# Expert part by twos of pairs, splits of tokens on VectorE, the last pair's copy out of a bank of its own

## The chip, the cores and the metric

One Trainium2 chip, one core. The metric is the device time of one execution in microseconds; of several executions the median counts.

## What is computed

x has 32 images of 64 channels and 16x16 positions, that is 256 tokens of 64 channels per image. A gate from the square root of the channels' covariance scales the normalised x and is added to it. Then the tokens go through a mixture of 8 experts (each 64 to 128 to 64 with a gelu), of which each image takes two, chosen by the mean over its tokens. Cut to that second part:

```python
x = x + conv_ref(ln_c(x), ...)              # gate from a matrix square root, per image
t = to_tokens(x)                            # 32 x 256 x 64
t = t + ffn_ref(ln_t(t), ...)

# ffn_ref(x):
logits = mean(x, axis=1) @ Wr + br          # one row per image
w = softmax(softmax(logits) * scale)        # scale from the loads of all experts
top_w, top_i = top_k(w, 2); top_w = softmax(top_w)
h = gelu(einsum('nd,edf->enf', x, W1) + b1)
y = einsum('enf,efd->end', h, W2) + b2
out = einsum('ne,end->nd', w_dense, y)      # the two experts of each image
out = layer_norm(out + x, gamma, beta)
```

## The kernel before

Two images make a pair and fill the 128 partitions (2 x 64 channels); there are 16 pairs, 8 half groups of two pairs, 4 groups. Each engine's program is written out by hand, and semaphores alone order the engines; within an engine the order is that of the code. Before the expert part, lists of steps interleave the layer norms and the matrix square roots of the four groups.

**The way into the routing.** For each half group j, POOL takes a power (`inverse_root`), VectorE normalises (`normalise`), TensorE turns the tokens to channels (`turn_back`), and ScalarE copies each pair out of the bank with a sum over its tokens (`copy_sum`: one ACTIVATE and one read of the accumulator a pair). `split_high` (ScalarE) and `split_low` (VectorE) write each half group as the sum of two 16-bit parts, and SyncE moves these with four DMAs a half group to `tl_split`. Of the 8 half groups, `LATE = 2` are split in the expert part, the others earlier. When all 16 sums are there, `sums_apart` (the mask, `r_mask`) begins the routing: a chain of some twenty small steps over VectorE, TensorE and ScalarE that ends with `b2_mix`. `keep_busy` puts products on TensorE that nobody reads, among them ten just ahead of the routing's logits.

**The expert part.** It goes pair by pair. For pair i:
- `hidden` (TensorE, L535): eight 16-bit matmuls of 256 columns into one of two places of two banks each; each matmul's weights are picked by a register that holds the expert's number, read from memory once for two pairs.
- `gelu` (ScalarE, L722): four activations of 128x256.
- `scale_w2` (POOL, L793): four 128x64 multiplications by the routing weights, in two slots.
- `mix` (TensorE, L581): four 32-bit matmuls (eight in the profile, two passes each) into one bank, `ps_y`.
- `add_residual` (VectorE, L1049) makes z; `turn_z` (TensorE, L591) turns it with two transposes; `square_z` (ScalarE, L731); `variance_z` (VectorE, L1056); `inverse_root_z` (POOL, L802), a power of 128x4; `normalise_z` (VectorE, L1060); `turn_out` (TensorE, L601), two transposes into one bank, `ps_zc`; `finish` (VectorE, L1067); and a store by SyncE.

TensorE's order is hidden(i), mix(i-1), turn_out(i-4), turn_z(i-2), for i from 1 on; the last pairs come without the parts that are done. VectorE and ScalarE run pairs 4 to 13 in a hardware loop of two pairs a turn, POOL and TensorE are written out. hidden(i) waits for gelu(i-2), as it takes its place; mix(i) waits for the residual of i-1, which reads the one bank.

Of the kernel before, what the change touches and what calls it, by code (L numbers as in the profile page):

```python
# [34 lines left out]
LATE = 2  # L35
# [4 lines left out]
DEPTH = 4  # L40
# [26 lines left out]
def build(nc, x, consts_in, smalls_in, w1_in, w2_in, out):  # L67
# [11 lines left out]
    with ctx:  # L79
# [79 lines left out]
        w2_s = sb("w2_s", [128, 2, 2, TOPK, C])  # L159
        h_s = sb("h_s", [128, 2, 2, TOPK, TOK])  # L160
        z_s = sb("z_s", [128, 2, TOK])
        zq_s = sb("zq_s", [128, 2, 4, C + 1])
        zv_s = sb("zv_s", [128, 2, 4])
        zr_s = sb("zr_s", [128, 2, 4])
        zn_s = sb("zn_s", [128, 2, 2, 128])
# [15 lines left out]

        ps_log = bank(7)[0:BATCH, 0:E]
# [56 lines left out]
        s_tl = sem("tokens_copied")  # L239
        s_x1b = sem("beta_added")  # L240
# [43 lines left out]
        def place(n, j):  # L284

            return bank(j ^ n)
# [18 lines left out]
        def of_pair(a, i):  # L305

            if isinstance(i, int):
                return a[:, i:i + 1] if len(a.shape) == 2 else a[:, i, :]
            return a[:, bass.ds(i, 1)] if len(a.shape) == 2 else a[:, bass.ds(i, 1), :].rearrange("q p t -> q (p t)")

        def follows(i, n):

            return not isinstance(i, int) or i >= n

        def run(step, i, r):

            if not isinstance(i, int) or 0 <= i < PAIRS:
                step(i, r)

        def over_pairs(engine, turn):  # L320

            last = PAIRS - 2
            for i in range(DEPTH):
                turn(i, i % 2)
            with engine.Fori(DEPTH, last, 2) as i:
                for r in range(2):
                    turn(i + r, r)
            for i in range(last, PAIRS + DEPTH):
                turn(i, i % 2)

# [6 lines left out]
        def _(sp):  # L337
# [16 lines left out]
            for i in range(PAIRS):  # L354
                sp.wait_ge(s_o, i + 1)
                sp.dma_start(out_cm[:, i, :], xs[:, i, :]).then_inc(s_out, 16)
            sp.wait_ge(s_out, 16 * PAIRS)
# [3 lines left out]
        def _(pe):  # L361
# [211 lines left out]
            def mix(i, r):  # L573

                pe.wait_ge(s_gelu, i + 1)
                pe.wait_ge(s_w2s, i + 1)
                if follows(i, 1):
                    pe.wait_ge(s_z, i)
                for k in range(TOPK):
                    for b in range(2):  # L580
                        mm = nc.tensor.matmul(ps_y[b * C:(b + 1) * C, :], w2_s[:, r, b, k, :], h_s[:, r, b, k, :],  # L581
                                              start=(k == 0), stop=(k == TOPK - 1))
                mm.then_inc(s_y, 1)

            def turn_z(i, r):

                pe.wait_ge(s_z, i + 1)
                if follows(i, 2):
                    pe.wait_ge(s_zn, i - 1)
                for h in range(2):  # L590
                    mm = nc.tensor.transpose(ps_zt[r][:, h * HALF:(h + 1) * HALF], z_s[:, r, h * HALF:(h + 1) * HALF],  # L591
                                             const("ident"))
                mm.then_inc(s_zt, 1)

            def turn_out(i, r):

                pe.wait_ge(s_zn, i + 1)
                if follows(i, 1):
                    pe.wait_ge(s_o, i)
                for h in range(2):  # L600
                    mm = nc.tensor.transpose(ps_zc[:, h * HALF:(h + 1) * HALF], zn_s[:, r, h, :], const("ident"))  # L601
                mm.then_inc(s_zc, 1)

            pe.wait_ge(s_rv, routed("b2_mix"))

            for i in range(1, PAIRS + DEPTH):
                r = i % 2
                if 2 <= i < PAIRS:
                    hidden(i, numbers)
                run(mix, i - 1, 1 - r)  # L610
                if i % 2 and i + 1 < PAIRS:
                    numbers = expert_numbers(ON_PE, (i + 1) // 2)
                run(turn_out, i - 4, r)
                run(turn_z, i - 2, r)
# [3 lines left out]
        def _(act):  # L618
# [50 lines left out]
            def copy_sum(j):  # L669

                act.wait_ge(s_tback, j + 1)
                for p in range(HP):
# [42 lines left out]
            def gelu(i, r):  # L715
                if follows(i, 2):
                    act.wait_ge(s_y, i - 1)
                for b in range(2):
                    act.wait_ge(s_h, 2 * i + b + 1)
                    for k in range(TOPK):  # L720
                        at = (b * TOPK + k) * TOK
                        a = nc.scalar.activation(h_s[:, r, b, k, :], ps_h[r][:, at:at + TOK], ACT.Gelu,  # L722
                                                 scale=of_pair(back_sel, 2 * i + b)[:, k:k + 1],
                                                 bias=of_pair(b1_sel, 2 * i + b)[:, k:k + 1])
                a.then_inc(s_gelu, 1)

            def square_z(i, r):
                act.wait_ge(s_zt, i + 1)
                if follows(i, 2):
                    act.wait_ge(s_zv, i - 1)  # L730
                nc.scalar.activation(zq_s[:, r, :, 0:C], ps_zt[r].rearrange("t (a c) -> t a c", c=C), ACT.Square,  # L731
                                     scale=float(C) ** -0.5).then_inc(s_zq, 1)

            def turn(i, r):
                run(gelu, i, r)
                if isinstance(i, int) and i < LATE:
                    split_high(2 * GROUPS - LATE + i)
                run(square_z, i - 2, r)

            act.wait_ge(s_rv, routed("back_sel"))  # L740
            over_pairs(act, turn)
# [3 lines left out]
        def _(pool):  # L745
# [3 lines left out]
            nc.gpsimd.memset(zq_s[:, :, :, C:], EPS_LN_T).then_inc(s_fill, 1)  # L749
# [400 lines left out]
```

## Time and profile before

| | |
|---|---|
| median of 3 runs | 123.24 us (123.1 to 124.45) |
| the profiled execution | 123.48 us, span 121.6 us |
| busy: TensorE, ScalarE, VectorE, POOL | 91%, 68%, 67%, 57% of the span |
| granted clock, mean | 0.993 |
| first mix, last finish | 76.9 us, 119.0 us from the span's start |

The page gives shares and groups; the chain of waits leads back from the last instruction to what released it; the timeline lists instructions in order of time with the idle time before each and what ended it.

### The profile page before, as it was taken

To read this page: it belongs to the slowest core of one execution; us is meant where nothing else is said; L and a number is where in the kernel's file an instruction comes from. 1 tells how busy PE (TensorE), PEld (TensorE's weight loads), DVE (VectorE), ACT (ScalarE), POOL (GpSimd) and SP (SyncE) were. 2 spreads that over 40 slices of the span, in tenths; PEclk is the share of its full clock that TensorE was granted. 3 is DMA by queue.
4 is the path that set the end of the run, shared out by engine and by line. 5 is a ranking of instruction groups with operands and counts; after the bars stand their busy time and mean duration, and the time that the engine had idled before them with its cause. 6 is when DMAs were issued, how large, how long until landed. Compare 5 with 4: busy or idle time off the path is not lost.

```text
span 121.6 us, 3891 instructions
## 1 busy us (share of the span) xinstructions
PE 111.0 (91%) x1389; PEld 88.4 (73%) x1389; DVE 81.2 (67%) x212; ACT 82.8 (68%) x219; POOL 69.6 (57%) x111
## 2 busy tenths in 40 slices
PE   6999899999999999999988799999999999999621
PEld 6899687979898999888777677566766677666410
DVE  1048999995346566977999773365676566756961
ACT  4046515657864468268989478999989999999310
POOL 2049999703300079655589002669978879788360
PEclk9999999999999999999999999999999999999997
DMA  2999300000000000000031445434311211121122
GB/s 55 323 326 277 82 5 0 5 0 8 0 5 8 0 5 0 5 0 0 0 69 41 95 102 106 95 66 88 88 46 49 86 43 43 49 78 54 43 86 86
DMA packets 9841, 7.66 MB, mean 63 GB/s; under 512 B 992, under 2 KB 9568, under 8 KB 9824
## 3 DMA queue, kind: packets, MB, share of 16 engines
q1 hardware_dynamic: 9824, 7.43, 22.3%
q8 instruction: 11, 0.18, 0.6%
q14 instruction: 6, 0.05, 0.1%
HBM read 3.23 MB, written 2.10 MB: 44 GB/s over the span
## 4 chain that ended last, share of the span: by engine, by line
PE 66%; DVE 14%; ACT 7%; issue 4%; POOL 3%; DMA 2%; SPq 0%; DVEq 0%; POOLq 0%; ACTq 0%
PE ps L448 11%; PE ps L581 10%; PE ps L373 10%; PE ps L535 8%; PE ps L390 4%; PE ps L411 4%; PE ps L601 4%; PE ps L382 3%; ACT h_s L722 3%; DVE var L822 3%; PE ps L457 3%; DVE tm L827 2%; PE ps L591 2%; DMA xs<-in_x 2%; POOL zr_s L802 2%
## 5 line engine op out<-in xcount | busy, mean ns | idle before, releaser
L756 POOL TENSOR_TENSOR rstd<-var,minus_half 128x8 f32<-128x8 f32 x16 | 27.2, 1722 | 13.0 <-DVE var L822 13.0
L722 ACT ACTIVATE h_s<-ps,b_sel,back_sel 128x256 f32<-128x256 f32 x64 | 31.1, 580 | 1.8 <-PE ps L535 1.2
L793 POOL TENSOR_TENSOR w_s<-w_all,w_sel 128x64 f32<-128x64 f32 x64 | 17.8, 309 | 10.3 <-DVE onehot_w L1038 8.4
L802 POOL TENSOR_TENSOR zr_s<-zv_s,minus_half 128x4 f32<-128x4 f32 x16 | 16.4, 1025 | 7.2 <-DVE zv_s L1056 7.0
L373 PE MATMUL ps<-consts,xs 128*128 128x128 f32 x128 | 18.3, 298 | 0.7 <-DVE xs L928 0.5
L373 PEld LDWEIGHTS ps<-consts,xs 128*128 128x128 f32 x128 | 16.6, 207 | 2.1 <-issue 1.0
L581 PE MATMUL ps<-h_s,w_s 128*64 128x256 f32 x128 | 17.3, 392 | 0.5 <-DVE b_mix L1041 0.3
L448 PE MATMUL ps<-V,T 64*64 64x65 f32 (+1 forms) x448 | 17.1, 221 | 0.1
L535 PE MATMUL ps<-tl_split,w_split 128*128 128x256 f16 x128 | 16.8, 274 | 0.0
L625 ACT ACTIVATE sq<-ps 128x512 f32<-128x512 f32 x16 | 9.5, 597 | 10.4 <-PE ps L373 10.4
L1049 DVE SCALAR_TENSOR_TENSOR z_s<-ps,b_mix,tl_cm 128x256 f32<-128x256 f32 x16 | 7.7, 484 | 12.7 <-PE ps L581 12.7
L660 ACT COPY V<-ps 128x260 f32<-128x260 f32 (+1 forms) x28 | 10.4, 374 | 8.1 <-PE ps L448 7.2
L448 PEld LDWEIGHTS ps<-V,T 64*64 64x64 f32 x448 | 14.6, 134 | 1.4 <-ACT V L660 0.2
L535 PEld LDWEIGHTS ps<-tl_split,w_split 128*128 x128 | 12.4, 97 | 2.2 <-issue 0.4
L822 DVE TENSOR_REDUCE var<-sq 128x8 f32<-128x520 f32 x16 | 10.9, 687 | 2.4 <-ACT sq L625 2.3
L581 PEld LDWEIGHTS ps<-h_s,w_s 128*64 128x64 f32 x128 | 7.9, 136 | 6.0 <-issue 2.3
L390 PE MATMUL ps<-consts,tm 128*128 128x128 f32 x64 | 9.6, 280 | 1.4 <-DVE tm L827 1.3
L827 DVE TENSOR_TENSOR tm<-ps,rstd 128x512 f32<-128x512 f32 x16 | 10.9, 679 | 0.0
L601 PE MATMUL ps<-consts,zn_s 128*128 128x128 f32 x32 | 7.0, 300 | 3.0 <-DVE zn_s L1060 3.0
L601 PEld LDWEIGHTS ps<-consts,zn_s 128*128 128x128 f32 x32 | 3.2, 140 | 8.7 <-issue 4.6
L390 PEld LDWEIGHTS ps<-consts,tm 128*128 128x128 f32 x64 | 7.1, 142 | 3.2 <-DVE tm L827 2.0
L878 DVE SCALAR_TENSOR_TENSOR T<-V,ident 128x256 f32<-128x256 f32 x16 | 6.5, 418 | 3.7 <-ACT V L660 2.6
(125 smaller groups left out, 181.0 us busy)
## 6 DMA issues: line engine op xcount, KB each, us to landing
xs<-in_x SPq DMA_DIRECT2D x8, 256.0 KB, 5.3
tl_split<-tl_half SPq DMA_DIRECT2D x32, 64.0 KB, 2.1
out_y<-xs SPq DMA_DIRECT2D x16, 128.0 KB, 1.7
w_all<-in_w SPq DMA_DIRECT2D x3, 256.0 KB, 6.3
smalls<-in_smalls SPq DMA_DIRECT2D x1, 178.0 KB, 5.6
consts<-in_consts SPq DMA_DIRECT2D x1, 97.5 KB, 4.7
consts<-in_consts SPq DMA_DIRECT2D x1, 64.0 KB, 1.9
```

What stands on the lines that cost most here:

```text
L373: mm = nc.tensor.matmul(place(n, j)[:, at:at + 128], xs[:, j * HP + p, h * HALF:(h + 1) * HALF], const("centre"), start=True, stop=True)
L390: mm = nc.tensor.transpose(to[:, at:at + 128], tm[:, j * HP + p, h, :], const("ident"))
L448: mm = nc.tensor.matmul(products(g)[rows, p, odd:], T[rows, g * GP + p, :], V[rows, g * GP + p, odd:], start=True, stop=True)
L535: mm = nc.tensor.matmul(ps_h[i % 2][:, at:at + TOK], w1_split[:, bass.ds(e, 1), part, :].rearrange("c e f -> c (e f)"), tl_split[:, i, b, ...
L581: mm = nc.tensor.matmul(ps_y[b * C:(b + 1) * C, :], w2_s[:, r, b, k, :], h_s[:, r, b, k, :], start=(k == 0), stop=(k == TOPK - 1))
L601: mm = nc.tensor.transpose(ps_zc[:, h * HALF:(h + 1) * HALF], zn_s[:, r, h, :], const("ident"))
L722: a = nc.scalar.activation(h_s[:, r, b, k, :], ps_h[r][:, at:at + TOK], ACT.Gelu, scale=of_pair(back_sel, 2 * i + b)[:, k:k + 1], bias=of_ ...
L756: nc.gpsimd.tensor_tensor(rstd[:, n, j, :], var[:, n, j, :], minus_half[:, 0:4 * HP], ALU.pow)\
L793: a = nc.gpsimd.tensor_tensor(w2_s[:, r, b, k, :], w2_all[:, bass.ds(e, 1), :].rearrange("f e c -> f (e c)"), of_pair(w_sel, 2 * i + b)[:, ...
L802: nc.gpsimd.tensor_tensor(zr_s[:, r, :], zv_s[:, r, :], minus_half[:, 0:4], ALU.pow).then_inc(s_zr, 1)
L822: nc.vector.tensor_reduce(var[:, n, j, :], sq[n][:, j % SQ_SLOTS, :, :], AX, ALU.add)\
L827: nc.vector.tensor_tensor(tok_groups(tm[:, hsl(j), :, :]), by_c(n, j), per_c(rstd[:, n, j, :]), ALU.mult)\
```

## The change

- **By twos.** Pairs 0 to 13 go through the steps behind mix in units of two (u = 0 to 6), pairs 14 and 15 alone (u = 7, 8). turn_z, turn_out, square, variance, power, normalise, finish and store of a unit are one group or one instruction of twice the width. hidden, gelu, scale_w2, mix and add_residual remain per pair. Two pairs of y share bank 4 and their residuals wait for both mixes; the last two pairs have banks of their own for y, z and the output.
- TensorE's order for a unit is hidden(2u+2), turn_z(u-1), hidden(2u+3), turn_out(u-2), mix(2u), mix(2u+1), then the next four experts' numbers.
- `w2_s` and `h_s` have four slots. The loops of VectorE and ScalarE are written out.
- **Splits.** `LATE = 5`: five of eight `split_low` stand in the expert part, ahead of the first residual on VectorE, and the last two `split_high` stand there too, as copies on VectorE. Ahead of the routing one `split_low` between two `normalise` steps goes away, and two behind the last.
- **Last copy.** `turn_back` of the last half group puts pair 15 into bank 4; VectorE copies it with its channel sum while ScalarE copies pair 14.

TensorE's instructions at the end, from the last hidden product on; before (L581 mix, L601 turn_out, L591 turn_z):

```order
L535 MATMUL ps<-tl_split,w_split 128x256
L581 MATMUL ps<-h_s,w_s 64x256 x4
L601 MATMUL ps<-consts,zn_s 128x128 x2
L591 MATMUL ps<-consts,z_s 128x128 x2
L581 MATMUL ps<-h_s,w_s 64x256 x4
L601 MATMUL ps<-consts,zn_s 128x128 x2
L591 MATMUL ps<-consts,z_s 128x128 x2
L601 MATMUL ps<-consts,zn_s 128x128 x2
L591 MATMUL ps<-consts,z_s 128x128 x2
L601 MATMUL ps<-consts,zn_s 128x128 x4
```

and in the changed kernel (L598 mix, L620 turn_out, L610 turn_z):

```order
L552 MATMUL ps<-tl_split,w_split 128x256
L620 MATMUL ps<-consts,zn_s 128x128 x4
L598 MATMUL ps<-h_s,w_s 64x256 x12
L610 MATMUL ps<-consts,z_s 128x128 x4
L598 MATMUL ps<-h_s,w_s 64x256 x4
L610 MATMUL ps<-consts,z_s 128x128 x2
L620 MATMUL ps<-consts,zn_s 128x128 x4
L610 MATMUL ps<-consts,z_s 128x128 x2
L620 MATMUL ps<-consts,zn_s 128x128 x8
```

The last mix stands ahead of six groups of transposes in both; now four of them serve one pair each and two of them a unit.

VectorE from the last step of the routing on; before (L1049 residual, L872 split_low, L1072 addition of beta):

```order
L1041 COPY b_mix<-ps 128x16
L1049 SCALAR_TENSOR_TENSOR z_s<-ps,b_mix,tl_cm 128x256
L872 TENSOR_TENSOR tl_half<-tl_cm,tl_half 128x512
L1049 SCALAR_TENSOR_TENSOR z_s<-ps,b_mix,tl_cm 128x256
L872 TENSOR_TENSOR tl_half<-tl_cm,tl_half 128x512
L1072 TENSOR_SCALAR xs<-xs,smalls 128x512
L1056 TENSOR_REDUCE zv_s<-zq_s 128x4
L1049 SCALAR_TENSOR_TENSOR z_s<-ps,b_mix,tl_cm 128x256
L1072 TENSOR_SCALAR xs<-xs,smalls 128x512
```

and in the changed kernel (L1141 and L918 the splits, L1104 residual, L1112 variance, L1122 normalise, L1130 finish):

```order
L1096 COPY b_mix<-ps 128x16
L1141 CAST tl_half<-tl_cm 128x512 x2
L918 TENSOR_TENSOR tl_half<-tl_cm,tl_half 128x512 x5
L1104 SCALAR_TENSOR_TENSOR z_s<-ps,b_mix,tl_cm 128x256 x2
L1112 TENSOR_REDUCE zv_s<-zq_s 128x8
L1135 TENSOR_SCALAR xs<-xs,smalls 128x512
L1104 SCALAR_TENSOR_TENSOR z_s<-ps,b_mix,tl_cm 128x256 x2
L1122 TENSOR_TENSOR zn_s<-ps,zr_s 128x512
L1112 TENSOR_REDUCE zv_s<-zq_s 128x8
L1130 SCALAR_TENSOR_TENSOR xs<-ps,smalls,xs 128x512
L1135 TENSOR_SCALAR xs<-xs,smalls 128x512
```

Seven instructions on splits stand ahead of the first residual, where none stood; the later steps are 512 and 8 wide in place of 256 and 4.

ScalarE from the first gelu on; before (L722 gelu, L646 split_high, L731 square):

```order
L722 ACTIVATE h_s<-ps,b_sel,back_sel 128x256 x4
L646 CAST tl_half<-tl_cm 128x512
L722 ACTIVATE h_s<-ps,b_sel,back_sel 128x256 x4
L646 CAST tl_half<-tl_cm 128x512
L722 ACTIVATE h_s<-ps,b_sel,back_sel 128x256 x4
L731 ACTIVATE zq_s<-ps 128x4x64
L722 ACTIVATE h_s<-ps,b_sel,back_sel 128x256 x4
L731 ACTIVATE zq_s<-ps 128x4x64
```

and in the changed kernel (L757 gelu, L767 square):

```order
L757 ACTIVATE h_s<-ps,b_sel,back_sel 128x256 x18
L767 ACTIVATE zq_s<-ps 128x8x64
L757 ACTIVATE h_s<-ps,b_sel,back_sel 128x256 x8
L767 ACTIVATE zq_s<-ps 128x8x64
L757 ACTIVATE h_s<-ps,b_sel,back_sel 128x256 x8
```

No split stands among the gelus any more, and a square of twice the width stands after the first two gelus of every second pair.

The diff, cut to its core:

```diff
-LATE = 2
+LATE = 5
-DEPTH = 4
+SLOTS = 4
+TWOS = (PAIRS - 2) // 2
...
+        last_turned = bank(4)[:, 0:TOK]
...
-        ps_y = bank(4)[:, 0:TOK]
-        ps_zc = bank(5)[:, 0:TOK]
-        ps_zt = [bank(6 + r)[:, 0:TOK] for r in range(2)]
+        last = range(PAIRS - 2, PAIRS)
+        y_bank, zt_bank, zc_bank = dict(zip(last, (0, 2))), dict(zip(last, (1, 3))), dict(zip(last, (4, 7)))
+        def of_bank(single, shared, i):
+            return bank(single[i])[:, 0:TOK] if i in single else bank(shared)[:, (i % 2) * TOK:(i % 2 + 1) * TOK]
+        def unit_pairs(u):
+            return range(2 * u, 2 * u + 2) if u < TWOS else range(u + TWOS, u + TWOS + 1)
...
             def turn_back(j):
                 pe.wait_ge(s_norm[1], j + 1)
-                turn_pairs(place(1, j), j).then_inc(s_tback, 1)
+                if j < 2 * GROUPS - 1:
+                    turn_pairs(place(1, j), j).then_inc(s_tback, 1)
+                    return
+                pe.wait_ge(s_tl, 6)
+                for p, to in ((0, place(1, j)), (1, last_turned)):
...
             def mix(i):
                 pe.wait_ge(s_gelu, i + 1)
                 pe.wait_ge(s_w2s, i + 1)
+                if i >= 2 and i not in y_bank:
+                    pe.wait_ge(s_z, 2 * (i // 2))
...
+            mix(0)
+            hidden(2, numbers)
+            mix(1)
+            hidden(3, numbers)
+            numbers = expert_numbers(ON_PE, 2)
+            for u in range(1, TWOS):
+                hidden(2 * u + 2, numbers)
+                turn_z(u - 1)
+                hidden(2 * u + 3, numbers)
+                if u >= 2:
+                    turn_out(u - 2)
+                mix(2 * u)
+                mix(2 * u + 1)
+                if u + 1 < TWOS:
+                    numbers = expert_numbers(ON_PE, u + 2)
...
             def copy_sum(j):
                 act.wait_ge(s_tback, j + 1)
-                for p in range(HP):
+                for p in range(HP if j < 2 * GROUPS - 1 else 1):
...
+            gelu(0)
+            gelu(1)
+            gelu(2)
+            gelu(3)
+            for u in range(1, TWOS):
+                gelu(2 * u + 2, [0])
+                square_z(u - 1)
+                gelu(2 * u + 2, [1])
+                gelu(2 * u + 3)
...
+            def copy_last_sum():
+                i = PAIRS - 1
+                dve.wait_ge(s_tback, 2 * GROUPS)
+                nc.vector.tensor_scalar(tl_cm[:, i, :], last_turned[:, :], 1.0, 0.0, ALU.mult, ALU.add,
+                                        accum_out=tl_sum[:, i:i + 1]).then_inc(s_tlv, 1)
...
-                    (split_low, 1), (normalise, 1, 6), (split_low, 2), (split_low, 3), (normalise, 1, 7),
-                    (split_low, 4), (split_low, 5),
+                    (split_low, 1), (normalise, 1, 6), (split_low, 2), (normalise, 1, 7),
...
+            copy_last_sum()
             dve.wait_ge(s_tl, 2 * GROUPS)
+            dve.wait_ge(s_tlv, 1)
...
+            def add_residual(i):
+                dve.wait_ge(s_y, i + 1 if i in y_bank else 2 * (i // 2) + 2)
...
+            for j in range(2 * GROUPS - 2, 2 * GROUPS):
+                dve.wait_ge(s_high, j)
+                nc.vector.tensor_copy(tl_half[:, 0, hsl(j), :], tl_cm[:, hsl(j), :]).then_inc(s_high, 1)
+            for j in range(2 * GROUPS - LATE, 2 * GROUPS):
+                split_low(j)
+            for u in range(1, TWOS):
+                add_residual(2 * u - 2)
+                add_residual(2 * u - 1)
+                if u >= 2:
+                    normalise_z(u - 2)
+                variance_z(u - 1)
+                if u >= 2:
+                    finish(u - 2)
```

## Rows read from the trace of the kernel before

**Rows 1.** The page: busy us, share of the span, instructions; granted clock by slices.
```profile
PE 111.0 (91%) x1389; PEld 88.4 (73%) x1389; DVE 81.2 (67%) x212; ACT 82.8 (68%) x219; POOL 69.6 (57%) x111
...
PEclk9999999999999999999999999999999999999997
```

**Rows 2.** Chain of waits in order of time, one pair: start us, us, what.
```profile
92.89 0.87 PE ps L535 x8
93.77 1.01 PE ps L581 x8
94.78 0.37 PE ps L601 x2
95.15 0.22 PE ps L591 x2
95.37 0.87 PE ps L535 x8
```

**Rows 3.** Timeline, ScalarE, one pair: start us, us, engine, line, operation, tiles.
```profile
93.63 1.93 ACT L722 ACTIVATE h_s<-ps,b_sel,back_sel 128x256 f32<-128x256 f32 x4 [0.22 <-PE ps L535]
...
95.49 0.38 ACT L731 ACTIVATE zq_s<-ps 128x256 f32<-128x256 f32 x1
...
95.96 1.93 ACT L722 ACTIVATE h_s<-ps,b_sel,back_sel 128x256 f32<-128x256 f32 x4
```

**Rows 4.** Timeline, the tokens' way into the routing.
```profile
63.40 3.39 POOL L756 TENSOR_TENSOR rstd<-var,minus_half 128x8 f32<-128x8 f32 x2 [0.34 <-DVE var L822]
...
65.82 1.28 DVE L872 TENSOR_TENSOR tl_half<-tl_cm,tl_half 128x512 f16<-128x512 f32 x2
...
67.02 0.68 DVE L827 TENSOR_TENSOR tm<-ps,rstd 128x512 f32<-128x512 f32 x1
...
68.25 1.28 PE L494 MATMUL ps<-ones_f 128*128 128x128 f32 x10
...
68.45 0.38 ACT L674 ACTIVATE tl_cm<-ps 128x256 f32<-128x256 f32 x1 [0.94 <-PE ps L390]
...
69.08 0.20 ACT L674 ACTIVATION_READ_ACCUMULATOR tl_cm<-ps 128x1 f32 x1
...
69.32 0.19 DVE L989 TENSOR_TENSOR r_mask<-tl_sum,consts 128x32 f32<-128x32 f32 x1 [0.42 <-ACT tl_cm L674]
```

**Rows 5.** Timeline, the first pairs of the expert part.
```profile
74.89 1.93 ACT L722 ACTIVATE h_s<-ps,b_sel,back_sel 128x256 f32<-128x256 f32 x4 [0.35 <-PE ps L535]
...
76.92 1.08 PE L581 MATMUL ps<-h_s,w_s 128*64 128x256 f32 x8 [0.29 <-DVE b_mix L1041]
...
77.67 7.45 SPq L352 DMA_DIRECT2D tl_split<-tl_half  x9
...
78.19 1.49 POOL L793 TENSOR_TENSOR w_s<-w_all,w_sel 128x64 f32<-128x64 f32 x4 [0.99 <-PE ps L581]
...
78.53 0.75 DVE L872 TENSOR_TENSOR tl_half<-tl_cm,tl_half 128x512 f16<-128x512 f32 x1
...
81.34 0.52 DVE L1072 TENSOR_SCALAR xs<-xs,smalls 128x512 f32<-128x512 f32 x1
...
85.58 1.04 POOL L793 TENSOR_TENSOR w_s<-w_all,w_sel 128x64 f32<-128x64 f32 x4
```

**Rows 6.** The page: a DMA issue's count, KB each, us to landing.
```profile
tl_split<-tl_half SPq DMA_DIRECT2D x32, 64.0 KB, 2.1
```

**Rows 7.** Timeline, the end.
```profile
112.78 1.08 PE L581 MATMUL ps<-h_s,w_s 128*64 128x256 f32 x8
...
113.90 0.48 DVE L1049 SCALAR_TENSOR_TENSOR z_s<-ps,b_mix,tl_cm 128x256 f32<-128x256 f32 x1 [0.22 <-PE ps L581]
...
116.39 0.42 DVE L1056 TENSOR_REDUCE zv_s<-zq_s 128x4 f32<-128x260 f32 x1
...
116.89 1.01 POOL L802 TENSOR_TENSOR zr_s<-zv_s,minus_half 128x4 f32<-128x4 f32 x1 [0.25 <-DVE zv_s L1056]
...
119.03 0.48 DVE L1067 SCALAR_TENSOR_TENSOR xs<-ps,smalls,xs 128x256 f32<-128x256 f32 x1 [0.53 <-PE ps L601]
```

More of the change, by code:

```diff
@@ L303, in number_of @@
             return numbers[(i % 2) * 2 * TOPK + b * TOPK + k]
[L305 to L329, printed above, removed]
         def per_c(ap):
@@ L583, in mix, with turn_z @@
                 mm.then_inc(s_y, 1)
[L585 to L592, printed above, removed]
-                mm.then_inc(s_zt, 1)
[L595 to L601, printed above, removed]
+            def turn_z(u):
+                if 2 <= u < TWOS:
+                    pe.wait_ge(s_zn, u - 1)
+                for i in unit_pairs(u):
+                    pe.wait_ge(s_z, i + 1)
+                    for h in range(2):
+                        at = slice(h * HALF, (h + 1) * HALF)
+                        mm = nc.tensor.transpose(ps_zt(i)[:, at], z_s[:, (i // 2) % 2, i % 2, at], const("ident"))
+                mm.then_inc(s_zt, 1)
@@ L602, in turn_out @@
+            def turn_out(u):
+                pe.wait_ge(s_zn, u + 1)
+                if 1 <= u < TWOS:
+                    pe.wait_ge(s_o, u)
+                for i in unit_pairs(u):
+                    for h in range(2):
+                        mm = nc.tensor.transpose(ps_zc(i)[:, h * HALF:(h + 1) * HALF], zn_s[:, (i // 2) % 2, i % 2, h, :],
+                                                 const("ident"))
                 mm.then_inc(s_zc, 1)
+            numbers = expert_numbers(ON_PE, 1)
@@ L604, in _ @@
             pe.wait_ge(s_rv, routed("b2_mix"))
[L606 to L614, printed above, removed]
+            mix(0)
+            hidden(2, numbers)
+            mix(1)
@@ new lines, in _ @@
+            hidden(3, numbers)
[10 more added lines that the diff above has]
+                    numbers = expert_numbers(ON_PE, u + 2)
+            mix(PAIRS - 2)
+            turn_z(TWOS - 1)
@@ L617, in _ @@
+            mix(PAIRS - 1)
+            turn_z(TWOS)
+            turn_out(TWOS - 2)
+            turn_z(TWOS + 1)
+            for u in range(TWOS - 1, TWOS + 2):
+                turn_out(u)
         @block.scalar
@@ L713, in _, with gelu @@
             nc.scalar.activation(warm[:, :], top_e[0:1, 0, 0:1], ACT.Gelu).then_inc(s_warm, 1)
[L715 to L718, printed above, removed]
+            def gelu(i, images=range(2)):
+                if i >= SLOTS and 0 in images:
+                    act.wait_ge(s_y, i + 1 - SLOTS)
+                for b in images:
                     act.wait_ge(s_h, 2 * i + b + 1)
@@ L1058, in normalise_z @@
[L1058 to L1068 removed]
+            def add_residual(i):
+                dve.wait_ge(s_y, i + 1 if i in y_bank else 2 * (i // 2) + 2)
+                if i >= 4:
+                    dve.wait_ge(s_zt, i // 2 - 1)
+                nc.vector.scalar_tensor_tensor(z_s[:, (i // 2) % 2, i % 2, :], ps_y(i), b2_mix[:, i:i + 1], tl_cm[:, i, :],
+                                               ALU.add, ALU.add).then_inc(s_z, 1)
```

195 lines of the change are left out of this document (109 added, 86 removed).

## The prediction, made before the changed kernel was run

> **What bounds the kernel now.** Read the shares first, then the chain of waits, then the timeline of one pair. TensorE is busy 91% of the span and at the upper clock level (2.4 GHz) throughout [rows 1]. From about 79 us on the chain is TensorE alone, and it repeats every 2.48 us: 0.87 hidden, 1.01 mix, 0.37 turn_out, 0.22 turn_z, sum 2.47 [rows 2]. Within it the groups don't cost what their matmuls cost: the four transposes of a pair take 0.37 + 0.22, the first two dearer by 0.15 only because they follow another kind of product. The expert part pays for changing groups four times a pair. ScalarE is close behind: four gelus 1.93, a square 0.38, the next pair's gelus 2.33 after the last ones [rows 3], so 0.14 less than TensorE's period. VectorE and POOL have more room. After the loop the part drains: from the last mix to the last finish a pair walks alone through six engines' steps, from 112.78 to 119.51 [rows 7].
>
> The profiled execution took 123.48 us (span 121.6), 0.24 above the median 123.24. I sum in its times and take 0.24 off at the end.
>
> **Front: splits and the last copy.** normalise of the last half group starts at 67.02, right after two split_lows (65.82 to 67.10, overlapping it slightly); the power it needs is done at 63.40 + 3.39 = 66.79 [rows 4]. One of the two splits goes behind the routing, so normalise can start about 66.82: 0.2 earlier. Then ScalarE copied pairs 14 and 15 one behind the other, 68.45 to 69.28, and the mask started 69.32. Now pair 15 goes to VectorE. ScalarE's share alone ends 0.36 earlier. VectorE's copy with a channel sum out of PSUM is not in the trace; nearest are its 128x256 residual from PSUM, 0.48 [rows 7], as the low end, and ScalarE's 0.38 plus 0.20 for the sum as the high end; I take 0.55, so 68.45 + 0.03 + 0.55 = 69.03 and 0.25 gained. But TensorE's filler runs 68.25 to 69.53 [rows 4] ahead of the logits, and it moves only with the first 0.2; its last product hides about 0.15, so I count 0.36 of the 0.45 (bounds 0.20 and 0.45). The routing chain behind is unchanged, and the first mix moves from 76.92 [rows 5] to 76.56.
>
> **Ramp: a burst on VectorE.** Before, four splits stood in this part: two casts on ScalarE and two subtractions on VectorE, among the pairs. Now seven operations stand on VectorE in a row between b2_mix and the first residual: two casts (half groups 6 and 7) and five subtractions (3 to 7). A cast there is not in the trace: low end the one-source 128x512 addition of beta, 0.52, high end the subtraction, 0.75 [rows 5]; I take 0.52, as it too has one source. Subtractions 0.65 each, from the two in 1.28 [rows 4]. Sum 1.04 + 3.25 = 4.3, from 76.5 to 80.8; then two residuals of 0.48: 81.75. What covers this: mix 0, hidden 2, mix 1 (which waits for gelu 1), hidden 3, hidden 4. With ScalarE's two casts gone the gelus run back to back. Four take 1.93 alone [rows 5], about 1.81 from start to start, since the next begins some 0.12 before the last one ends. From 74.89 - 0.36 = 74.53 on, gelu 1 ends at 78.25, gelu 2 at 80.05, gelu 3, which waits for hidden 3, at 81.9. TensorE: mix 1 at 78.35, hidden 3 at 79.4, hidden 4 at 80.35 to 81.2, turn_z of pairs 0 and 1 done by 82.0, hidden 5 (behind gelu 3) at 82.0, two mixes, hidden 6 at 85.0. So the burst is hidden up to about 82; each us more is a us more at the end. Behind the burst on the queues: the splits' DMAs. Nine issues of SyncE took 7.45 us, 0.83 each [rows 5], and land 2.1 us later [rows 6]. The fourth split's four are issued by 78.1 + 3.3, landed by 83.5, needed at 85.0; later ones are needed 4.7 apart and come 3.3 apart. The output stores queue behind them and are late in the middle, not at the end.
>
> **Twos in the steady part.** Per two TensorE now does hidden, turn_z (4 transposes), hidden, turn_out (4 transposes), mix, mix. Hidden: 2 x 0.87 = 1.74. Transposes: 0.44 for four at the pace of turn_z [rows 2], or 0.59 with one dear entry each; no row has a hidden ahead of a transpose, I take 0.49. Mixes: the first 1.01 with its entry, the second between 0.86 (1.01 less the 0.15 of a change) and 1.01; I take 0.95. Sum 1.74 + 0.98 + 1.96 = 4.68 to 4.7; bounds 4.49 and 4.94, the latter no gain on 2 x 2.47. Is something else longer? ScalarE: two times 1.81 and one 128x512 square, at most the two of 0.38 that it replaces, 4.4. VectorE: two residuals 0.96, normalise of 128x512 0.68 [rows 4], variance and finish at most two of the single ones, 0.84 and 0.96 [rows 7]: 3.4. POOL: eight scalings in twice 1.04 [rows 5] and one power of 128x8, 1.70 (two in 3.39 [rows 4]): 3.8. None is. Newly, both residuals wait for the second mix, since they share a bank: 0.04 to start and twice 0.48 [rows 7], 1.0 us until turn_z may take the second; hidden, 0.87, and the first two transposes, 0.22, stand before it on TensorE. It just fits. Powers of 128x8 end 4.7 into a two; their normalise comes at 5.7.
>
> Hidden 6 at 85.0, four twos of 4.7: hidden 14 starts at 103.8.
>
> **The end.** hidden 14, turn_z, hidden 15, turn_out, mixes 12 to 14 with a turn_z, mix 15: 7.0 us by the same prices, end 110.85. From there the last steps: residual 15 stands behind the variance of pairs 12 and 13 on VectorE, to 111.75 (0.4 lost); turn_z, square, two variances of 0.42 [rows 7] to 113.2; POOL has three powers in a row, 1.70 from 111.35 and two of 1.01 [rows 7], to 115.0; normalise 15 waits for the finish of pairs 12 and 13 (128x512, between 0.48 and 0.96, I take 0.75) to 115.75; transposes 0.45; finish 0.48: 116.7. That is 5.85 from the last mix to the last finish, against 5.65 before (113.86 to 119.51): banks of their own take out the wait of turn_z 15, and the three powers give it back.
>
> Last finish 116.7 against 119.51: 2.8 less. I take 2.6 to leave some room for the hand-overs. 123.48 - 2.6 = 120.9, less 0.24: **120.7 us**.
>
> **Rivals.**
> *Twos no cheaper than two pairs.* If each change of group costs the same however long the group, or turn_z waits for the second residual, a two costs 4.94: 4 x 0.24 and 0.24 in the end, 1.2 more, 121.9. For it: the margin of that wait is 0.1. Against: turn_z behind turn_out costs 0.22, not 0.37.
>
> *The burst is longer: slower side.* Place: VectorE between b2_mix and residual 0, with POOL scaling w2 of pairs 2 and 3 at that time (its two further slots let it start before mix 0 ends). Four scalings take 1.04 alone and 1.49 beside one subtraction, which itself took 0.75 instead of 0.65 [rows 5]. There POOL loses much and VectorE little, but with operations back to back on both the turns could fall the other way. If every operation of the burst lets one scaling (0.26) pass first, 7 x 0.26 = 1.8: residual 1 ends at 83.6, the kernel takes 122.4. It decides for slower than before where the burst ends 2.6 us past its cover, and by 1% at 3.8, that is 1.2 us for each of its seven operations; at 0.75 + 0.74, a subtraction and a blocked scaling, it is 10.4 us, residual 1 at 87.9, and the kernel at 126.5. The Trainium skill, "SBUF — State Buffer", section "Who interferes with whom", has a rule for this: a VectorE instruction in a two-port mode, or with two SBUF inputs, and a GpSimd instruction that reads SBUF lock each other out, and the one that starts second waits for the whole of the other. The trace agrees where POOL was second (1.49 for 1.04); that VectorE waits for a whole scaling it does not show.
>
> *The front alone.* The ramp's and the end's gains are lost to waits that I don't see and only 0.36 and the twos' 1.2 stay: 121.7.
>
> **Numbers.** Forecast 0.63 (119.7 to 121.4); twos no cheaper 0.13; the burst 0.13, of which 0.08 within 1% of before and 0.05 slower; front and twos alone 0.08; better than all this 0.03. The range takes the forecast, both cases near 121.8 and the mild burst: 119.6 to 122.5. A change of 1% (1.2 us, 122.0 and 124.5) is about what a measurement of this kernel can tell from none. Faster by over 1%: 0.63 + 0.03 and most of the two cases near 121.8, 0.11, so 0.77. Slower by over 1%: 0.05 and 0.03 for things that I don't see, 0.08. Within: 0.15.
>
> **What would show it.** In the profile after: the first mix at 76.4 to 76.8 (front); residual 0 starting at 80.5 to 81.5, and hidden 5 waiting for a gelu and not for turn_z (ramp); hidden of even pairs 4.6 to 4.8 apart with no idle time of TensorE ahead of turn_z (twos); 5.6 to 6.1 us from the last mix's end to the last finish's, with POOL's three powers back to back (end). The prediction is wrong if twos are 4.9 or more, if TensorE stands idle more than 0.5 us ahead of the first turn_z, or if the routing's mask starts no earlier than 69.2.

## The result, and the profile after

The changed kernel takes **121.5 us** (median; 121.26 to 122.27), the kernel before 123.23; the ratio is 0.9872, 95% interval 0.9837 to 0.9907. Timed again as the base of the experiments it took 121.24 against 123.21, 0.9833 (0.9793 to 0.9872). So it is 1.3 to 1.7% faster, inside the range of 119.6 to 122.5 and 0.5 to 0.8 us slower than the forecast of 120.7. The execution shown here took 122.27 us (span 120.3).

From the page of the kernel after, the shares and the granted clock by slices (answering to [rows 1]):

```profile
PE 109.3 (91%) x1389; PEld 88.4 (73%) x1389; DVE 80.2 (67%) x195; ACT 79.5 (66%) x208; POOL 68.5 (57%) x104
...
PEclk9999999999999999999999999999999999999955
```

TensorE's busy time fell by 1.7 us with the same instruction count, and its granted clock is at half, the lower level, in both last slices, where before only the last one fell, to 7.

The first 63 us, which the change doesn't touch, differ between executions: POOL's last two powers of the token statistics start at 63.40 before [rows 4], at 63.66 here, at 63.02 in the repeat, and between 62.28 and 63.16 in the experiments. So stages are measured from that start. (POOL is GpSimd.) The timeline of the kernel after gives the marks (start us, us, engine, line, operation, tiles):

```profile
63.66 3.39 POOL L796 TENSOR_TENSOR rstd<-var,minus_half 128x8 f32<-128x8 f32 x2 [0.35 <-DVE var L868]
...
67.08 0.69 DVE L873 TENSOR_TENSOR tm<-ps,rstd 128x512 f32<-128x512 f32 x1 [0.33 <-POOL rstd L796]
...
68.32 1.28 PE L511 MATMUL ps<-ones_f 128*128 128x128 f32 x10
...
68.52 0.42 DVE L925 TENSOR_SCALAR_CACHE_REDUCE tl_cm<-ps 128x256 f32<-128x256 f32 x1 [0.75 <-PE ps L504]
...
69.06 0.19 DVE L1044 TENSOR_TENSOR r_mask<-tl_sum,consts 128x32 f32<-128x32 f32 x1
69.53 0.23 PE L559 MATMUL ps<-smalls,r_mask 128*32 128x8 f32 x2
...
76.89 1.08 PE L598 MATMUL ps<-h_s,w_s 128*64 128x256 f32 x8 [0.29 <-DVE b_mix L1096]
...
85.62 1.05 PE L552 MATMUL ps<-tl_split,w_split 128*128 128x256 f16 x8
...
104.32 1.05 PE L552 MATMUL ps<-tl_split,w_split 128*128 128x256 f16 x8
```

The last three are the first mix, hidden 6 and hidden 14. Before, hidden 6 and 14 stood at 87.79 and 107.57. By stages, in us (the first is the prediction's front, the second its ramp, the third its twos, the last two its end; the fifth is called the drain here):

| stage | before | forecast | after | repeat |
|---|---|---|---|---|
| last powers to first mix | 13.52 | 13.16 | 13.23 | 13.22 |
| first mix to hidden 6 | 10.87 | 8.44 | 8.73 | 8.70 |
| hidden 6 to hidden 14 (four twos) | 19.78 | 18.80 | 18.70 | 18.79 |
| hidden 14 to last mix's end | 6.29 | 7.00 | 7.20 | 7.19 |
| last mix's end to last finish's | 5.65 | 5.85 | 6.67 | 6.28 |
| sum | 56.11 | 53.25 | 54.53 | 54.18 |

The stages fell by 1.58 and 1.93 us together, the medians by 1.73 and 1.97, so nothing speaks for a gain ahead of the first stage. Two of the five terms came out within 0.1 us, two were 0.2 to 0.3 short, and the drain missed by 0.4 to 0.8. The drain in the timeline of the kernel after:

```profile
111.94 2.61 POOL L844 TENSOR_TENSOR zr_s<-zv_s,minus_half 128x8 f32<-128x8 f32 x2 [2.96 <-DVE zv_s L1112]
...
113.68 0.42 DVE L1112 TENSOR_REDUCE zv_s<-zq_s 128x4 f32<-128x260 f32 x1 [0.24 <-POOL zr_s L844]
114.02 1.01 DVE L1122 TENSOR_TENSOR zn_s<-ps,zr_s 128x512 f32<-128x512 f32 x2
...
114.75 1.48 PE L620 MATMUL ps<-consts,zn_s 128*128 128x128 f32 x6 [2.01 <-DVE zn_s L1122]
114.84 1.01 POOL L844 TENSOR_TENSOR zr_s<-zv_s,minus_half 128x4 f32<-128x4 f32 x1 [0.30 <-DVE zn_s L1122]
115.84 0.75 DVE L1130 SCALAR_TENSOR_TENSOR xs<-ps,smalls,xs 128x512 f32<-128x512 f32 x1 [0.81 <-PE ps L620]
...
116.98 0.69 PE L620 MATMUL ps<-consts,zn_s 128*128 128x128 f32 x2 [0.75 <-DVE zn_s L1122]
117.70 0.48 DVE L1130 SCALAR_TENSOR_TENSOR xs<-ps,smalls,xs 128x256 f32<-128x256 f32 x1 [0.39 <-PE ps L620]
```

Two suspects stand in it. The variance of pair 15 (113.68) waits for POOL's power of pairs 12 and 13, and the power of pair 15 (114.84) for their normalise. And TensorE, idle for 2.01 us, comes back at the lower level: two transposes take 0.69, which at the upper level take 0.44 (116.13 in the profile of the clock experiment below).

### The profile page after: what moved, and what is told of

Read it like the earlier page. It is cut to its first block, busy times and chain, and to the rows that moved or that the text cites. A ratio compares the mean times of both kernels' runs of the same rounds, so it can differ in the third digit from the quotient of the medians.

```text
span 120.3 us, 3702 instructions
## 1 busy us (share of the span) xinstructions
PE 109.3 (91%) x1389; PEld 88.4 (73%) x1389; DVE 80.2 (67%) x195; ACT 79.5 (66%) x208; POOL 68.5 (57%) x104
## 4 chain that ended last, share of the span: by engine, by line
PE 61%; DVE 12%; POOL 8%; issue 7%; DMA 4%; ACT 4%; SPq 1%; POOLq 0%; DVEq 0%; ACTq 0%
PE ps L458 11%; PE ps L552 10%; PE ps L598 8%; PE ps L383 6%; DMA xs<-in_x 4%; PE ps L421 4%; PE ps L400 4%; POOL zr_s L844 3%; PE ps L392 3%; POOL rstd L796 3%; DVE var L868 3%; PE ps L620 3%; PE ps L467 3%; DVE tm L873 3%; PE ps L511 2%
## 5 line engine op out<-in xcount | busy, mean ns | idle before, releaser
L757 ACT ACTIVATE h_s<-ps,b_sel,back_sel 128x256 f32<-128x256 f32 x64 | 30.7, 592 | 2.0 <-PE ps L552 1.9
L833 POOL TENSOR_TENSOR w_s<-w_all,w_sel 128x64 f32<-128x64 f32 x64 | 18.9, 331 | 7.9 <-DVE onehot_w L1093 7.9
L383 PE MATMUL ps<-consts,xs 128*128 128x128 f32 x128 | 17.6, 289 | 1.7 <-DMA xs<-in_x 1.2
L844 POOL TENSOR_TENSOR zr_s<-zv_s,minus_half 128x8 f32<-128x8 f32 (+1 forms) x9 | 13.6, 1515 | 8.5 <-DVE zv_s L1112 8.2
L383 PEld LDWEIGHTS ps<-consts,xs 128*128 128x128 f32 x128 | 15.8, 198 | 3.2 <-DMA xs<-in_x 1.1
L598 PE MATMUL ps<-h_s,w_s 128*64 128x256 f32 x128 | 15.8, 386 | 0.3 <-DVE b_mix L1096 0.3
L552 PEld LDWEIGHTS ps<-tl_split,w_split 128*128 x128 | 11.7, 97 | 5.4 <-issue 3.0
L598 PEld LDWEIGHTS ps<-h_s,w_s 128*64 128x64 f32 x128 | 8.4, 136 | 5.0 <-issue 1.0
L1104 DVE SCALAR_TENSOR_TENSOR z_s<-ps,b_mix,tl_cm 128x256 f32<-128x256 f32 x16 | 7.1, 478 | 5.9 <-PE ps L598 5.9
L1112 DVE TENSOR_REDUCE zv_s<-zq_s 128x8 f32<-128x520 f32 (+1 forms) x9 | 5.7, 634 | 5.7 <-ACT zq_s L767 5.4
L400 PE MATMUL ps<-consts,tm 128*128 128x128 f32 x60 | 8.9, 280 | 0.3 <-DVE tm L873 0.2
L620 PE MATMUL ps<-consts,zn_s 128*128 128x128 f32 x32 | 5.9, 314 | 2.8 <-DVE zn_s L1122 2.8
L802 POOL TENSOR_TENSOR w_all<-w_all,w_scale 128x1024 f32<-128x1024 f32 x1 | 1.9, 1897 | 11.2 <-ACT w_scale L670 11.2
```

Source lines behind the costliest of these rows:

```text
L383: mm = nc.tensor.matmul(place(n, j)[:, at:at + 128], xs[:, j * HP + p, h * HALF:(h + 1) * HALF], const("centre"), start=True, stop=True)
L400: mm = nc.tensor.transpose(to[:, at:at + 128], tm[:, j * HP + p, h, :], const("ident"))
L552: mm = nc.tensor.matmul(ps_h[i % 2][:, at:at + TOK], w1_split[:, bass.ds(e, 1), part, :].rearrange("c e f -> c (e f)"), tl_split[:, i, b, ...
L598: mm = nc.tensor.matmul(ps_y(i)[b * C:(b + 1) * C, :], w2_s[:, i % SLOTS, b, k, :], h_s[:, i % SLOTS, b, k, :], start=(k == 0), stop=(k == ...
L757: a = nc.scalar.activation(h_s[:, i % SLOTS, b, k, :], ps_h[i % 2][:, at:at + TOK], ACT.Gelu, scale=back_sel[:, 2 * i + b, k:k + 1], bias= ...
L833: a = nc.gpsimd.tensor_tensor(w2_s[:, i % SLOTS, b, k, :], w2_all[:, bass.ds(e, 1), :].rearrange("f e c -> f (e c)"), w_sel[:, 2 * i + b, ...
```

## The experiments

Each is the kernel after with one edit, timed against the kernel before in the same session. First the base once more.

> The changed kernel again, as the base that the other runs are set against. Its profiled execution took 122.27 us where its three other runs took 121.26 to 121.71; I expect a median of 121.2 to 121.8, and a TensorE clock that falls to the half level in the last two slices here too, since the idle time of 2.0 us ahead of turn_out of pairs 12 and 13 does not depend on the run.

121.24 us, as expected; the clock in the last two slices read 7 and 5, so it fell later than expected. The transposes of pairs 12 to 14 took 0.87 at the upper level and those of pair 15 again 0.69. The idle time is the same 2.01 us, but where the clock falls differs between executions, and with it the drain: 6.28 us here, 6.67 in the first trace.

**The filler ahead of the logits.**

```diff
-                    (keep_busy, 5),
+                    (keep_busy, 3),
```

> TensorE's filler ahead of the logits is cut from five products (ten records, 1.28 us from 68.32) to three. Theory: the mask is ready at 69.25, and the filler alone kept the logits back until 69.53, so the first mix and the end come 0.25 to 0.30 us earlier. Rival: the front is bound by the chain through ScalarE's copy anyway, or the clock falls for the routing and its products take longer: 0 or slower.

From the normalise of the last half group to the first mix: 9.59 us instead of 9.80. From its timeline:

```profile
67.13 0.83 PE L511 MATMUL ps<-ones_f 128*128 128x128 f32 x6
...
67.87 0.19 DVE L1044 TENSOR_TENSOR r_mask<-tl_sum,consts 128x32 f32<-128x32 f32 x1
...
68.12 0.23 PE L559 MATMUL ps<-smalls,r_mask 128*32 128x8 f32 x2 [0.15 <-DVE r_mask L1044]
```

The logits now wait for the mask and start 0.25 behind it; after, they started 0.47 behind it and waited for nothing but the filler. So the filler held 0.21 us of the front, a little less than the 0.25 to 0.30 expected. The median, 121.11 (ratio 0.9818, 0.9776 to 0.9861), is not told apart from the base; in its profiled execution the drain was 6.75, with the clock low in both last slices.

**The clock in the drain.**

```diff
             turn_z(TWOS + 1)
-            for u in range(TWOS - 1, TWOS + 2):
-                turn_out(u)
+            keep_busy(7)
+            turn_out(TWOS - 1)
+            turn_out(TWOS)
+            keep_busy(3)
+            turn_out(TWOS + 1)
```

> Ten filler products are put into TensorE's idle time after the last mix: seven behind the last turn_z, three between the turn_outs of pairs 14 and 15, into a bank that nobody reads any more. Theory: the idle 2.0 us lets the clock fall to the half level, and turn_out of pairs 12 and 13 and those behind it then cost 1.06 instead of 0.44 and 0.70 instead of 0.44; kept at the upper level, the last finish comes 0.6 to 0.9 us earlier. Rival: the drain is set by POOL's three powers and VectorE's order, and the transposes are slow for another reason (their group change): 0 to 0.2 us.

The drain takes 6.05 us, and its clock is at the upper level to the end. Page and timeline:

```profile
PEclk9999999999999999999999999999999999999999
```

```profile
112.12 1.73 PE L511 MATMUL ps<-ones_f 128*128 128x128 f32 x14
...
114.30 0.88 PE L620 MATMUL ps<-consts,zn_s 128*128 128x128 f32 x6 [0.45 <-DVE zn_s L1125]
...
116.13 0.44 PE L620 MATMUL ps<-consts,zn_s 128*128 128x128 f32 x2 [0.29 <-DVE zn_s L1125]
```

That is 0.62 less than in the first trace and 0.23 less than in the repeat, so the theory's size holds only where the clock falls early; the median, 121.22 (0.9815, 0.9778 to 0.9852), shows nothing. At 6.05 the drain is still 0.2 over the forecast.

**The waits in the drain.**

```diff
-                    pool.wait_ge(s_zn, u - 1)
+                    pool.wait_ge(s_zn, min(u, TWOS) - 1)
...
-                    dve.wait_ge(s_zr, u - 1)
+                    dve.wait_ge(s_zr, min(u, TWOS) - 1)
```

> In the drain the variance of pair 15 no longer waits for the power of pairs 12 and 13, and its power no longer for their normalise: it waits for those of pairs 10 and 11, whose slots it writes. Theory: power 15 follows power 14 at once, 0.3 us earlier, but normalise 15 stands behind the finish of pairs 12 and 13 on VectorE, which waits for the slow transposes: 0 to 0.1 us at the end by itself. Rival: the two waits are what lengthened the drain by 0.8 us against the forecast: 0.3 us or more earlier.

The drain takes 5.70 us and the kernel 120.74 (0.9797, 0.9756 to 0.9839). Against the repeat that is 0.58, but the clock stayed at the upper level to the last finish here; against the 6.05 of the filled drain, where it did too, the waits are worth 0.35. The rival was right. Timeline:

```profile
111.35 3.58 POOL L844 TENSOR_TENSOR zr_s<-zv_s,minus_half 128x8 f32<-128x8 f32 x3 [2.96 <-DVE zv_s L1112]
...
112.43 0.74 DVE L1112 TENSOR_REDUCE zv_s<-zq_s 128x4 f32<-128x260 f32 x2
...
113.09 0.68 DVE L1122 TENSOR_TENSOR zn_s<-ps,zr_s 128x512 f32<-128x512 f32 x1
```

My expectation had overlooked what is queued behind the waiting variance: the normalise of pairs 12 and 13. Without the wait both variances run back to back, that normalise starts at 113.09, at once behind its power, where it started at 113.43 in the repeat, and all that follows moves with it. POOL's three powers stand in a row.

> Of the two waits of the drain only the one of the variance of pair 15 on VectorE is taken from pairs 10 and 11; its power still waits for the normalise of pairs 12 and 13. Theory: the variance holds up VectorE, and with it the normalise of pairs 12 and 13, by 0.33 us, and its wait alone brings what both bring: 5.7 to 5.8 us from the last mix's end to the last finish's instead of 6.28. Rival: the power of pair 15 behind its wait sets the end: 5.95 to 6.2.

With the first of the two edits left out, the same row of three powers appears, and normalise of pairs 12 and 13 starts 2.17 us after the last mix's end, as with both. So the variance's wait alone was the cause; the power's wait follows from it. The drain took 6.05, above the 5.7 to 5.8 expected and inside the rival's range, but not the rival's way: the third power ends 4.00 us after the last mix's end, as with both edits (4.01), and 0.36 ahead of the normalise of pair 15. Here the clock fell:

```profile
110.56 3.58 POOL L844 TENSOR_TENSOR zr_s<-zv_s,minus_half 128x8 f32<-128x8 f32 x3 [2.96 <-DVE zv_s L1112]
...
114.97 0.69 PE L620 MATMUL ps<-consts,zn_s 128*128 128x128 f32 x2 [0.60 <-DVE zn_s L1122]
```

The median is 120.72 (0.9815, 0.9776 to 0.9854), like that with both. So the two causes stand side by side: with the clock high, waits taken out bring 6.05 to 5.70; with the waits out, a clock that stays up brings 6.05 to 5.70 as well.

> The three edits together: three filler products ahead of the logits instead of five, the two waits of the drain taken from pairs 10 and 11, and fillers in TensorE's idle time of the drain (six instead of seven, since turn_out of pairs 12 and 13 now comes 0.33 us earlier). Theory: filler and waits are worth 0.2 and 0.5 us and add up, the clock is worth little more once the waits are gone (the transposes took 0.44 there already): 9.6 us from the normalise of the last half group to the first mix, 5.6 to 5.75 from the last mix's end to the last finish's, a median of 120.4 to 120.6. Rival: the front's 0.2 is lost again in the ramp, where POOL and ScalarE set the pace: 120.7.

Front 9.58 and drain 5.70 came as expected, but first mix to hidden 6 took 8.80 instead of 8.70, and the median was 120.77 (0.9805, 0.9742 to 0.9867), no better than the waits alone. The 0.1 is not shown to be the front's: with the variance's wait alone out, and the full filler, that stage took 8.79 too. The fillers in the drain add nothing to the 5.70 of the waits alone, where the clock had stayed up by itself. Three versions have medians of 120.7 to 120.8, 0.5 us below the kernel after; their intervals overlap the base's (0.9793 to 0.9872), so what the wait costs is read from the drain and not from the medians.

**The last copy, where no filler hides it.** On top of three filler products:

```diff
-                for p in range(HP if j < 2 * GROUPS - 1 else 1):
+                for p in range(HP):
...
-            copy_last_sum()
```

> ScalarE copies pair 14 and pair 15 again one behind the other, and the filler ahead of the logits stays at three products, so that it hides nothing. From the normalise of the last half group to the first mix it was 9.58 us with VectorE's copy and this filler, 9.80 with the copy and five products, 9.90 before. Theory: the copy beside ScalarE's is worth 0.25 us where no filler hides it: 9.80 to 9.87. Rival: it is worth what it showed under the full filler, 0.10: 9.68.

It took 9.91 us from that normalise to the first mix, against 9.58 and 9.59 with VectorE's copy: the copy is worth 0.33, more than the theory's 0.25, and of this the full filler left 0.10 (9.90 to 9.80).

**The order on TensorE.**

```diff
                 turn_z(u - 1)
+                mix(2 * u)
                 hidden(2 * u + 3, numbers)
                 if u >= 2:
                     turn_out(u - 2)
-                mix(2 * u)
                 mix(2 * u + 1)
```

> Within a two the first mix is put between turn_z and the second hidden, so that no two mixes stand side by side; banks, slots and the grouping of the transposes stay. A two takes 4.70 us on average in the kernel after, and its two adjacent mixes 1.88. Theory: adjacency is where the mixes save, so they go back to 1.01 each and a two takes 4.8 to 4.9, 0.7 to 1.2 us in all, from hidden 6 to hidden 14 0.5 to 0.8. Rival: a two is cheaper because of its deeper slots and wider transposes and the order of the mixes costs nothing: 18.7 to 18.8 us from hidden 6 to hidden 14 as now, the same time.

It took 19.61 us from hidden 6 to hidden 14 instead of 18.79, 4.90 a two, with a median of 122.38 (0.991, 0.987 to 0.995), 1.1 us above the base. TensorE in its timeline, one two:

```profile
94.66 1.05 PE L552 MATMUL ps<-tl_split,w_split 128*128 128x256 f16 x8
95.55 0.74 PE L610 MATMUL ps<-consts,z_s 128*128 128x128 f32 x4
96.21 1.08 PE L598 MATMUL ps<-h_s,w_s 128*64 128x256 f32 x8
97.23 1.05 PE L552 MATMUL ps<-tl_split,w_split 128*128 128x256 f16 x8
98.11 0.60 PE L620 MATMUL ps<-consts,zn_s 128*128 128x128 f32 x4
98.65 1.08 PE L598 MATMUL ps<-h_s,w_s 128*64 128x256 f32 x8
99.66 1.05 PE L552 MATMUL ps<-tl_split,w_split 128*128 128x256 f16 x8
```

From start to start: hidden 0.89 and 0.88, transposes 0.66 and 0.54, mixes 1.02 and 1.01. This is the longest of the four twos (5.00): its turn_z waits 0.15 for a residual, the only wait for another engine that TensorE's profile shows in them; without a wait a two takes 4.86 here and 4.61 in the kernel after. Banks, slots and wide transposes are those of the kernel after, and yet 0.20 of the 0.24 us that a two saves on average are gone with the order of the groups. Of the 0.25 between twos without a wait the two mixes account for about 0.15 (1.02 and 1.01, against 1.88 for both side by side) and turn_z, now ahead of a mix, for 0.09 (0.53 from start to start, against 0.44).

**The burst.** Longer by two casts, shorter by two subtractions (put behind the first two variances), and the two casts back on ScalarE behind gelu 0 and gelu 1:

```diff
+        longer = sb("longer", [128, 2, HP, TOK], f16)
...
+            for j in range(2):
+                nc.vector.tensor_copy(longer[:, j, :, :], tl_cm[:, hsl(j), :])
```

> Two further casts of the same shape (into a buffer that nobody reads) stand ahead of the burst on VectorE, 1.0 us more. Theory of the prediction: the cover ends at 82 and the burst fills it (turn_z waited 0.19 us for the second residual), so all of it shows: 9.5 to 9.7 us from the first mix to hidden 6 instead of 8.70, the median 0.8 to 1.0 us up. Rival: there is slack, as the gelus set the ramp: at most 0.4.

It came out between theory and rival: hidden 5 is 0.60 later and hidden 6 0.52 (9.22 us) for 0.89 us more of casts, median 121.86 (0.9874, 0.982 to 0.9928). The cover was 0.3 us longer than the burst. The chain of waits now runs through the burst, which it never did in the kernel after:

```profile
75.75 0.89 DVE longer L1141 x2
...
77.54 3.49 DVE tl_half L919 x5
81.03 0.41 DVE z_s L1105
...
81.48 0.83 PE ps L611 x4
```

```diff
-            for j in range(2 * GROUPS - LATE, 2 * GROUPS):
+            for j in range(2 * GROUPS - LATE, 2 * GROUPS - 2):
...
+                    split_low(2 * GROUPS - 3 + u)
```

> The last two subtractions (half groups 6 and 7, needed 15 and 20 us later) move behind the first and the second variance of the expert part, 1.4 us less in the burst. Theory: hidden 5 waits for gelu 3 as well, which ends at the same time as the wait for the residuals, so the ramp gains 0 to 0.15 us. Rival: the burst, whose subtractions took 0.72 instead of 0.65, is what made the ramp 0.27 us longer than forecast: 0.25 us or more from the first mix to hidden 6.

It took 8.73 us from the first mix to hidden 6, median 121.27 (0.9805, 0.9755 to 0.9855): nothing gained. The burst doesn't set the ramp.

```diff
             gelu(0)
+            split_high(2 * GROUPS - 2)
             gelu(1)
+            split_high(2 * GROUPS - 1)
...
-            for j in range(2 * GROUPS - 2, 2 * GROUPS):
-                dve.wait_ge(s_high, j)
-                nc.vector.tensor_copy(tl_half[:, 0, hsl(j), :], tl_cm[:, hsl(j), :]).then_inc(s_high, 1)
```

> The two casts go back to ScalarE, behind gelu 0 and gelu 1, where they cost 0.50 us each from start to start before; the burst on VectorE is 0.9 shorter. Theory: gelu 3 gates hidden 5, so both casts show nearly whole: 0.7 to 0.9 us from the first mix to hidden 6, 9.4 to 9.6 instead of 8.70. Rival: the shorter burst and the gelus' waits for TensorE absorb them: 0.3 or less.

It took 9.61 us, 0.91 more, with a median of 122.12 (0.9921, 0.9896 to 0.9947), 0.9 above the base. The chain goes through ScalarE:

```profile
76.07 0.63 ACT tl_half L682
76.70 1.83 ACT h_s L759 x4
78.53 0.51 ACT tl_half L682
79.04 2.68 ACT h_s L759 x6
```

So the gelus gate hidden 5 as soon as the casts stand among them; with the rest of the change in place, having the casts on VectorE, which has the room, is worth 0.9 us.

## Why the prediction was right, and where it missed

**Front: 0.36 forecast, 0.29 to 0.30 found.** The normalise came 0.20 earlier, as worked out (3.62 to 3.42 behind the powers). The copy's step was mis-sized twice: it took 0.43 with its sum, not the 0.55 taken, but the filler let through only 0.10 of it, where the prediction counted 0.16. The line of the prediction on where the first mix would stand, 76.4 to 76.8, missed on both sides, 76.89 in the first trace and 76.24 in the repeat, because the powers started 0.26 later and 0.38 earlier than in the trace before; shifted by that, both give 76.6.

**Ramp: 2.43 forecast, 2.14 to 2.17 found.** The burst took 4.50 instead of 4.3 (76.75 to 81.25) and stayed under its cover, which ended 0.3 later than forecast: hidden 5 came 5.73 after the first mix, not 5.44. That is the missing 0.3, and it is the gelus' way and not the burst: gelu 3 ends 5.59 and hidden 5 starts 5.73 after the first mix in the repeat, and just so with the shorter burst. Half of it lies in one hand-over: mix 1 starts 0.26 behind gelu 1's end, where the prediction took 0.10.

**Twos: 4.7 forecast, 4.68 and 4.70 found.** The sum held, three of its prices did not. The chain of waits of the kernel after, one two:

```profile
90.30 0.98 PE ps L552 x8
91.28 0.44 PE ps L610 x4
91.72 0.87 PE ps L552 x8
92.59 0.49 PE ps L620 x4
93.08 1.88 PE ps L598 x16
94.96 0.98 PE ps L552 x8
```

A hidden behind a mix costs 0.98, not 0.87 [rows 2]; turn_z is 0.05 cheaper than the 0.49 taken, and the two mixes cost 1.88, not 1.96. The errors cancel, which is luck: 4.66 here. In the next two turn_z waited 0.16 for the second residual, the margin that the prediction called 0.1, and it took 4.82. The rival that twos are no cheaper is out, and the order of groups is shown to be why they are cheaper.

**hidden 14 to the last mix: 7.0 forecast, 7.2 found.** Here the sum itself is off: its own prices for these groups (two hidden at 0.87, three groups of transposes at 0.49, mixes at 1.01, 0.95, 0.95 and 1.01) add up to 7.13. The rest stays unassigned: from start to start the turn_out and the turn_z ahead of mixes took 0.56 and 0.59, and the three mixes side by side 2.74 instead of 2.91.

**The drain: 5.85 forecast, 6.28 to 6.67 found.** This is the step that failed. The prediction had POOL's three powers in a row and saw no wait between them, and both of its signs for the end, 5.6 to 6.1 us and powers back to back, failed. The variance of pair 15 waits for the power of pairs 12 and 13, and stands ahead of their normalise. That cost 0.35 with the clock high. The rest, 0.2 to 0.6 over the filled drain's 6.05, is the clock, which the prediction took to stay at the upper level as it had nearly to the end before [rows 1]. With both taken away the drain took 5.70, just below the forecast's 5.85, and that nearness is in part luck. The prediction put the finish of pairs 12 and 13 behind the third power; with the waits gone it starts 0.40 ahead of that power's end. And its sum has no term for the normalise of pair 15, which takes 0.42.

**The number.** With the wait out the medians are 120.72 to 120.77, the forecast's 120.7; but ramp and end were still 0.5 short together, and the prediction had held back about 0.2. The 121.24 and 121.5 lie near the 121.7 of the rival of the front alone, yet not for its reason: the ramp kept 2.14 of its 2.43, and the largest part of what is missing lies in the drain.

**The slower side** needed VectorE to let a scaling of POOL pass ahead of each operation of the burst. The durations of single instructions in the kernel after say what happened (minimum, median, maximum in ns; first line the scalings ahead of the burst, second and third beside each other, fourth from the first residual on, last the subtractions before the routing):

```profile
L833 POOL TENSOR_TENSOR w_s<-w_all,w_sel x8: 290/291/293, 75.0 to 76.7; 128x64 f32<-128x64 f32 x8
...
L833 POOL TENSOR_TENSOR w_s<-w_all,w_sel x6: 496/736/737, 77.4 to 80.7; 128x64 f32<-128x64 f32 x6
...
L918 DVE TENSOR_TENSOR tl_half<-tl_cm,tl_half x5: 775/777/781, 77.7 to 80.5; 128x512 f16<-128x512 f32 x5
...
L833 POOL TENSOR_TENSOR w_s<-w_all,w_sel x9: 285/287/288, 81.4 to 83.4; 128x64 f32<-128x64 f32 x9
...
L918 DVE TENSOR_TENSOR tl_half<-tl_cm,tl_half x3: 668/680/680, 59.3 to 66.1; 128x512 f16<-128x512 f32 x3
```

One scaling goes with each subtraction, in step; the 496 ns are of a scaling that began beside the second cast. POOL pays, 736 ns for 291; VectorE pays 0.10 us for a subtraction, so the seven operations took 4.50 us, 0.2 more than forecast, and never come near the 1.8 us of that rival. The Trainium skill, "SBUF — State Buffer", section "Who interferes with whom", says that a VectorE instruction with two SBUF inputs and a GpSimd instruction that reads SBUF contend, and that one with at most one SBUF input, outside the two-port modes, doesn't. The trace agrees: POOL's 736 ns beside the subtractions, and 285 to 288 from the residuals on, which read one of their two tensors from PSUM (the first three scalings of the nine run beside them, the rest beside no VectorE instruction). That VectorE waits for the whole of a scaling, as the prediction put the rule, the trace does not show: it lost 0.10 us beside a scaling of 0.29.

## What to carry to other kernels

Price a reordering on an engine that is always busy by its changes of kind: here the order with two mixes side by side saved 0.20 us a round with the same products. Before an end stage is summed, list for every slot wait what is queued behind it on its engine: a wait copied from the steady part cost 0.35 us in the drain, though the slot it guards was long free. And where filler keeps an engine busy ahead of a product, making its input earlier gains only what the filler lets through (0.10 of 0.33 us here) until the filler is cut.

## What the runs showed of the hardware

TensorE's clock can fall at one place in one execution and later in another of the same program, with the same work and the same idle time: in the drain of the kernel after it fell as the transposes of pairs 12 to 14 began in the first trace (six of them took 1.48 us) and behind them in the repeat (0.87). In the profiled execution with the shorter burst it fell in the routing, where nothing had been changed (stretches in us from the span's start; PE, PEld, DVE, ACT and POOL busy, the granted clock, the DMA share and GB/s):

```profile
73.00:75.00 2.00, 2.00 (x12) 1.43 (x11) 0.34 (x2) 1.25 (x4) 1.13 (x5) 0.53 0.00 0
75.00:77.00 2.00, 1.95 (x16) 1.14 (x14) 0.00 (x0) 2.00 (x6) 2.00 (x9) 0.61 0.00 0
```

Between the normalise of the last half group and the first mix it took 11.25 us instead of 9.80; its 121.96 us are the highest of that kernel's eight runs.
